# Another order of the start of a gated cross-attention and FP4 feed-forward kernel

## The edit

- Loads: the router comes first, on SyncE's queue instead of ScalarE's; both sequences of the first chunk and then the bias come before packed weights; the context comes before the scales of the down weights.
- W_q: VectorE sums its rows, and ScalarE computes sum - 256 * W_q in two instructions; the score weights' scale takes the factor -1/256 back out. The copy of the turned router goes from ScalarE to VectorE.
- The first two sequences are normalised by ScalarE (`Identity` with a scale and a shift that VectorE finds) instead of VectorE.
- `act` has three places instead of two (`s % ACT_RING` wherever `act` is indexed; not all shown).
- All engines' programs up to step 3 have another order: VectorE takes the statistics of sequence 1's second layer norm ahead of two weight splits, and the unpacking of pair 2 and the turn and statistics of sequence 2 ahead of the first activations; GpSimd takes both square roots of the second layer norm before pair 1. Step 1's up projection goes by halves as well, and a half starts on the high part of the activations, before its low part is there. Dummy matmuls (`warm`) are placed otherwise: 14, 2, 2, 4, 4 and 4 instead of 14 and 8.
- PSUM: turned tile 2 also goes to an accumulator bank, and the rotation of the banks is renumbered.

```diff
+    ACT_RING = 3
...
-    FIRST_STEPS = ((1, 1, 2, 3, 5, 6, 7, 9, 10, 10), (7, 8, 8, 9, 10, 11, 12, 14, 15, 15))
+    FIRST_STEPS = ((None, None, 2, 3, 5, 6, 7, 9, 10, 10), (7, 8, 8, 9, 10, 11, 12, 14, 15, 15))
...
 
         def tiles_after_gate(n):
+            if n == 2:
+                return [down_tile_of(2)]
             return [tile_of(n + 2)] if n > 1 and n + 2 < UNITS else []
 
         def tiles_after_up(n):
-            return [down_tile_of(2)] if n == 2 else []
+            return [tile_of(4)] if n == 2 else []
 
         def tiles_after_down(n):
             return [down_tile_of(n + 2)] if n % 2 == 1 and n > 1 and n + 2 < UNITS else []
...
+        for what, bank in ((("tile", 0), 3), (("tile", 1), 2), (("gate", 0), 0), (("up", 0), 1), (("gate", 1), 3),
+                           (("up", 1), 2)):
             place(what, bank)
 
 
-        a, b, c, d = 0, 2, 1, 3
+        a, b, c, d = 0, 1, 3, 2
         for s in range(2, UNITS, 2):
             place(("gate", s), a)
             for k in tiles_after_gate(s):
...
         def bank_of(kind, i):
-            if kind == "tile" and i in (3, 4):
-
-                return acc_ps[:, i - 3, :]
+            if kind == "tile" and 2 <= i <= 4:
+
+                return acc_ps[:, i % 2, :]
             return ring_ps[:, BANK[kind, i], :]
...
                     sp.dma_start(ctx_sb[h * SETS:(h + 1) * SETS, b0:b1, :], ctx_v[:, b0:b1, :]).then_inc(done, 16)
 
+            sp.dma_start(router_sb[:, :], router).then_inc(router_loaded, 16)
             load_x(0, 1, x_loaded[0])
+            load_x(1, 2, x_loaded[1])
             sp.dma_start(bq_sb[:, :], b_q.rearrange("(k p) -> p k", p=P),
                          allow_slow_non_contiguous=True).then_inc(small_loaded, 16)
             load_rows(0, 0, sp)
             load_down(0)
-            load_x(1, 2, x_loaded[1])
+            load_ctx(0, CB, ctx_loaded)
             sp.dma_start(down_scales_sb[:, :, :, :].rearrange("p a r b -> p a (r b)"),
                          scale_down).then_inc(down_scales_loaded, 16)
-            load_ctx(0, CB, ctx_loaded)
             for i in (1, 2):
                 for m in range(2):
                     load_rows(i, m, sp)
...
@@ -484,10 +488,11 @@
             scale_rows_of(0, 1)
             root_2(0)
             scale_down_of(0)
+            root_2(1)
             for i in range(2):
                 scale_rows_of(1, i)
-            root_2(1)
             scale_down_of(1)
+            root_1(CB)
             for i in range(2):
                 scale_rows_of(2, i)
             for c in range(CHUNKS):
...
-            sc.dma_start(router_sb[:, :], router).then_inc(router_loaded, 16)
...
                 sc.activation(x_sb[:, b, :], att_ps[:, b % CB, :], ACT.Copy).then_inc(x_copied, 1)
 
             def normalise(b):
                 q = b % CB
-                sc.wait_ge(shift_2_ready, b - CB + 1)
-                sc.wait_ge(ln2_turned, b - CB + 1)
+                sc.wait_ge(shift_2_ready, b + 1)
+                if b >= CB:
+                    sc.wait_ge(ln2_turned, b - CB + 1)
+                x_now = att_ps[:, q, :] if b < CB else x_sb[:, b, :]
                 for h in range(HALVES):
 
                     sc.activation(normed[:, q, h, :].rearrange("p (i j) -> p i j", i=2),
-                                  x_sb[:, b, h * D:(h + 1) * D].rearrange("p (j i) -> p i j", i=2), ACT.Identity,
+                                  x_now[:, h * D:(h + 1) * D].rearrange("p (j i) -> p i j", i=2), ACT.Identity,
                                   bias=shift_2[:, q, h:h + 1], scale=rstd_2[:, q, h:h + 1]).then_inc(normed_ready, 1)
...
             def square(s):
                 sc.wait_ge(gate_done, s + 1)
-                if s >= RING:
-                    sc.wait_ge(inter_lo, s - RING + 1)
-                sc.activation(act[:, s % RING, :], bank_of("gate", s), ACT.Square).then_inc(squared, 1)
+                if s >= ACT_RING:
+                    sc.wait_ge(inter_lo, s - ACT_RING + 1)
...
+            sc.wait_ge(wq_summed, 1)
+            for e in range(KT):
+                sc.activation(wq_sb[:, e, :], wq_sb[:, e, :], ACT.Identity, bias=wq_sum[:, e:e + 1],
+                              scale=-float(D)).then_inc(wq_centered, 1)
             x_t_out(0)
-            sc.wait_ge(router_turned, 1)
-            sc.activation(router_t[:, :, :], acc_ps[:, 0, 0:KT * SETS].rearrange("p (k n) -> p k n", k=KT),
-                          ACT.Copy).then_inc(router_copied, 1)
             sc.wait_ge(score_w_done, 1)
             sc.activation(score_w[:, :, :], acc_ps[:, 1, 0:KT * SETS].rearrange("p (k n) -> p k n", k=KT),
-                          ACT.Copy, scale=SCORE_SCALE).then_inc(score_w_copied, 1)
+                          ACT.Copy, scale=-SCORE_SCALE / D).then_inc(score_w_copied, 1)
+            x_t_out(1)
+            lead_out(0)
             compact(0)
-            sc.wait_ge(down_scales_loaded, 16)
-            sc.activation(scales_sb[:, :, 4:6, :].rearrange("p r a b -> p a r b"), down_scales_sb[:, :, :, :],
-                          ACT.Copy).then_inc(down_scales_placed, 1)
             sc.wait_ge(gates_loaded, 16 * 2)
             sc.activation(gates[:, :], gates_in[:, :], ACT.Tanh).then_inc(gates_ready, 1)
             sc.wait_ge(gates_ready, 1)
             sc.activation(half_gate[:, :], gates[:, :], ACT.Copy, scale=0.5).then_inc(gates_ready, 1)
-            x_t_out(1)
-            lead_out(0)
+            sc.wait_ge(down_scales_loaded, 16)
+            sc.activation(scales_sb[:, :, 4:6, :].rearrange("p r a b -> p a r b"), down_scales_sb[:, :, :, :],
+                          ACT.Copy).then_inc(down_scales_placed, 1)
             probs_out(0)
+            compact(1)
             lead_out(1)
-            compact(1)
             rows_high(0)
+            normalise(0)
+            probs_out(1)
+            ln2_high(0)
             rows_high(1)
-            ln2_high(0)
-            probs_out(1)
             x_out(0)
+            compact(2)
             down_tile_high(0)
-            compact(2)
+            normalise(1)
             ln2_high(1)
+            square(0)
             rows_high(2)
-            square(0)
             x_out(1)
+            tanh(0)
             square(1)
             rows_high(3)
-            tanh(0)
             tanh(1)
             for c in range(CHUNKS):
                 for n in range(UNITS):
...
             def inter_of(s):
                 dve.wait_ge(up_done, s + 1)
                 dve.wait_ge(gated, s + 1)
-                a = act[:, s % RING, :]
+                a = act[:, s % ACT_RING, :]
                 dve.tensor_tensor(a, a, bank_of("up", s), ALU.mult).then_inc(inter_done, 1)
 
-
             dve.wait_ge(wq_loaded, 16)
-            mark("wq_mean", dve.tensor_reduce(wq_mean[:, :], wq_sb[:, :, :], AXIS.X, ALU.add))
-            after("wq_mean")
-            mark("wq_mean_neg", dve.tensor_scalar(wq_mean_neg[:, :], wq_mean[:, :], -1.0 / D, None, ALU.mult))
-            after("wq_mean_neg")
-            for e in range(KT):
-                dve.tensor_scalar(wq_sb[:, e, :], wq_sb[:, e, :], wq_mean_neg[:, e:e + 1], None,
-                                  ALU.add).then_inc(wq_centered, 1)
+            dve.tensor_reduce(wq_sum[:, :], wq_sb[:, :, :], AXIS.X, ALU.add).then_inc(wq_summed, 1)
+            dve.wait_ge(router_turned, 1)
+            dve.tensor_copy(router_t[:, :, :],
+                            acc_ps[:, 0, 0:KT * SETS].rearrange("p (k n) -> p k n", k=KT)).then_inc(router_copied, 1)
             dve.wait_ge(iota_made, 1)
             dve.wait_ge(tokens_loaded, 16)
             dve.tensor_tensor(hits[:, :, :, :], tok_sb[:, :, :].rearrange("p h k -> p k h").unsqueeze(3)
@@ -904,7 +898,6 @@
             input_stats(0)
             input_variance(0)
             input_stats(1)
-            input_variance(1)
             dve.wait_ge(mask_made, 3)
             dve.tensor_scalar(allowed[:, :, :], allowed[:, :, :], 0.5, MASKED, ALU.is_lt, ALU.mult).then_inc(mask_made, 1)
             dve.wait_ge(mask_made, 4)
...
@@ -918,34 +911,37 @@
             find_lead(0)
             find_where(0)
             weigh(0)
+            input_variance(1)
             for stage in range(3):
                 unpack(0, stage)
             read_scores(1)
             find_top(1)
             find_lead(1)
-            find_where(1)
             update_stats(0)
             update_variance(0)
-            normalise(0)
+            find_where(1)
+            find_shift(0)
             weigh(1)
             rows_low(0)
             unpack(1, 0)
             unpack(1, 1)
             ln2_low(0)
-            unpack(1, 2)
-            rows_low(1)
-            down_tile_low(0)
             update_stats(1)
             update_variance(1)
-            normalise(1)
+            rows_low(1)
+            find_shift(1)
+            unpack(1, 2)
+            down_tile_low(0)
+            for stage in range(3):
+                unpack(2, stage)
             ln2_low(1)
```

(111 more changed lines are left out.)

1 line of the change is left out of this document (removed).

## The program it belongs to

```python
q = einsum('bsd,ed->bse', layernorm(x), W_q) + b_q
scores = einsum('bse,ne->bsn', q, desc_router) * scale      # masked, top 2, softmax -> weights
x = x + tanh(g_xattn) * einsum('bsn,bnd->bsd', weights, ctx)
t = layernorm(x)
gate, up = t @ Wg.T, t @ Wu.T                               # Wg, Wu, Wd = dequantised FP4
gelu = tanh(0.79788 * (gate + 0.044715 * gate ** 3)) * gate * 0.5 + gate * 0.5
x = x + tanh(g_ffn) * ((gelu * up) @ Wd.T)
```

## Baseline

| what | value |
|---|---|
| time, median of 3 runs | 326.53 us (325.35 to 328.2) |
| the profiled execution's own time | 325.74 us |
| its span | 323.9 us |
| TensorE busy | 308.0 us, 95% |
| VectorE busy | 221.6 us, 68% |
| ScalarE busy | 153.8 us, 47% |
| GpSimd busy | 128.8 us, 40% |

### Its profile

The page is one execution under the profiler, slowest core; times in us unless marked ns, Lnnn a source line. Parts: engine busy times, 40 slices in busy tenths (PEclk is TensorE's granted clock), DMA queues, the critical chain, the costliest instruction groups (busy, mean ns, idle before and its releaser), DMA issues.

```text
span 323.9 us, 4584 instructions
## 1 busy us (share of the span) xinstructions
PE 308.0 (95%) x1548; PEld 252.9 (78%) x1548; DVE 221.6 (68%) x464; ACT 153.8 (47%) x285; POOL 128.8 (40%) x124
## 2 busy tenths in 40 slices
PE   6768889999999999999999999999999999999994
PEld 4546678787778788788788887888788888888884
DVE  4876889899887469677566668669556555444444
ACT  2443646556556554355445454454464544444441
POOL 5342464455454323344333333334433333344220
PEclk9989999999999999999999999999999999999999
DMA  8990360001000020113000021110100001110001
GB/s 187 289 176 0 95 164 3 0 4 33 0 0 2 0 34 11 25 27 72 32 1 2 0 32 20 24 22 33 35 0 0 0 10 25 26 42 32 2 0 66
DMA packets 37719, 12.36 MB, mean 38 GB/s; under 512 B 30208, under 2 KB 35648, under 8 KB 37696
## 3 DMA queue, kind: packets, MB, share of 16 engines
q1 hardware_dynamic: 35024, 11.48, 16.0%
q10 hardware_dynamic: 2576, 0.59, 0.9%
q0 software_dynamic: 96, 0.01, 0.0%
HBM read 8.39 MB, written 2.10 MB: 32 GB/s over the span
## 4 chain that ended last, share of the span: by engine, by line
PE 73%; DVE 8%; issue 7%; POOL 6%; ACT 2%; DMA 2%; SPq 1%; POOLq 0%; DVEq 0%; ACTq 0%
PE ring_ps L1162 46%; PE acc_ps L1196 16%; PE acc_ps L1210 7%; POOL act_lo L468 3%; POOL w_nat L450 2%; DMA x_sb<-in_x_dram 2%; PE att_ps L1076 1%; DVE act L881 1%; PE att_ps L1118 1%; POOL w_nat L461 1%; PE ring_ps L1154 1%; DVE w_lo L854 1%; ACT act L604 1%; PE att_ps L1126 1%; POOL rstd L434 1%
## 5 line engine op out<-in xcount | busy, mean ns | idle before, releaser
L468 POOL TENSOR_TENSOR act_lo<-act,act_hi 128x512 fp32r<-128x512 f32 x63 | 81.4, 1293 | 134.6 <-ACT act_hi L615 130.9
L1162 PE MATMUL ring_ps<-xt_hi,w_hi 128*128 128x512 f32 (+1 forms) x262 | 105.2, 401 | 3.3 <-DVE w_lo L859 1.2
L1162 PE MATMUL ring_ps<-xt_lo,w_hi 128*128 128x512 f32 (+1 forms) x262 | 101.4, 387 | 0.0
L1162 PE MATMUL ring_ps<-xt_hi,w_lo 128*128 128x512 f32 (+1 forms) x262 | 101.3, 387 | 0.0
L604 ACT ACTIVATE act<-ring_ps 128x512 f32<-128x512 f32 x64 | 38.2, 596 | 96.7 <-PE ring_ps L1162 93.0
L875 DVE SCALAR_TENSOR_TENSOR act<-act,ring_ps 128x512 f32<-128x512 f32 x64 | 43.8, 684 | 47.6 <-ACT act L604 47.6
L881 DVE SCALAR_TENSOR_TENSOR act<-act,ring_ps 128x512 f32<-128x512 f32 x64 | 43.8, 685 | 30.8 <-ACT act L608 29.9
L1162 PEld LDWEIGHTS ring_ps<-xt_hi,w_hi 128*128 128x128 f32 x262 | 49.7, 190 | 15.1 <-issue 4.3
L1162 PEld LDWEIGHTS ring_ps<-xt_lo,w_hi 128*128 128x128 f32 x262 | 49.6, 189 | 10.3
L1162 PEld LDWEIGHTS ring_ps<-xt_hi,w_lo 128*128 128x128 f32 x262 | 49.8, 190 | 8.2
L608 ACT ACTIVATE act<-act 128x512 f32<-128x512 f32 x64 | 40.3, 631 | 21.3 <-DVE act L875 21.3
(11 more groups left out here) (110 smaller groups left out, 298.6 us busy)
## 6 DMA issues: line engine op xcount, KB each, us to landing
out_dram<-x_sb SPq DMA_DIRECT2D x8, 256.0 KB, 2.0
x_t<-in_x_dram SPq DMA_DIRECT2D x48, 32.0 KB, 2.1
w_nat<-w_nat SPq DMA_DIRECT2D x96, 16.0 KB, 1.9
x_sb<-in_x_dram SPq DMA_DIRECT2D x1, 1024.0 KB, 8.2
packed<-L_ffn_gate_W_packed_dram SPq DMA_DIRECT2D x3, 256.0 KB, 2.9
packed<-n_L_ffn_up_W_packed_dram SPq DMA_DIRECT2D x3, 256.0 KB, 3.2
packed<-L_ffn_down_W_packed_dram SPq DMA_DIRECT2D x6, 128.0 KB, 4.5
ctx_sb<-in_ctx_dram SPq DMA_DIRECT2D x2, 384.0 KB, 7.6
```

The lines of the kernel that those rows point to most:

```text
L468: pool.tensor_tensor(act_lo[:, s % RING, :], act[:, s % RING, :], act_hi[:, s % RING, :].bitcast(F32), ALU.subtract).then_inc(inter_lo, 1)
L1162: i = pe.matmul(into[:, tok], wt[:, n, w], xt[:, c % 2, k, tok], start=first, stop=(k, j) == last)
```

## A guess before measuring

TensorE sets the pace after the first 45 us, unchanged; only the start, a chain through all engines, can alter. Four terms there sum to 5.0 us, so 326.5 becomes 321.5 us, range 318.3 to 325.2.

## On the chip

The kernel now needs 1.5% less time.

The changed kernel takes 322.16 us (median of 4 runs, 320.25 to 322.58) against 326.58 us before (4 runs); the ratio is 0.9853, 95% interval 0.9826 to 0.9881. It is 4.4 us or 1.5% faster.

The account below looks back on a forecast made before the run.

Parts of the forecast that it names:

- Earlier loads and shorter centring: At the start, VectorE's 0.78 us wait for the second sequence goes and centring W_q takes it fewer steps: 0.8 us.
- Statistics ahead of the splits: Second sequence's statistics, at 24.92 us behind a weight split though its attention ends at 22.61 us, come first: 2.3 us.
- Starting on the high part: Projections of a half start on the high part instead of after the low part, at 29.06 us: 0.7 us.
- The wait of 1.22 us before step 3: TensorE's wait before 42.66 us shrinks through VectorE's earlier turn, unpacking and statistics and a third activation place: 1.2 us.
- Normalising on ScalarE: Instead of VectorE: adds one small instruction and frees about 1 us of VectorE; counted as nil.
- dummies that may raise the clock: More dummy matmuls may raise the granted clock, averaging 0.85 from 24 to 30 us; not counted.

## Review

### Why the prediction was right

The forecast was 321.5 us, and 322.16 us was measured: right in sign and size, and in the main in its place, the start; 1.92 of the 2.33 us by which the profile's last step is earlier are there at step 3. That the sum came so near is partly luck: one of its terms, 0.8 us, did not come in the profiled execution, a part counted as nil was worth more, and two costs were left out.

**The main cause.** In the start VectorE waits again and again for ScalarE, GpSimd and TensorE, and the new order shortens these waits: from the first scores to the third sequence's scores VectorE's idle time fell from 6.90 to 3.34 us, though it worked 0.86 us longer. That this comes from the later part of the change, and not from its loads, is shown by two kernels that have half of it: with everything from the first sequence's attention on changed, and the loads and first scores as before, the kernel took 322.84 us; with only the loads and first scores changed, 325.33 us; the kernel before took 326.63 us beside them. Inside the later part no single order bears the gain: with the second sequence's statistics put back behind two weight splits the changed kernel took 323.98 us, with normalising back on VectorE 324.17, with two places for activations 323.91, with projections waiting for the low part 323.28. These prices, 1.8, 2.0, 1.75 and 1.1 us, are each uncertain by more than a microsecond, and they add up to 6.7 us, more than the whole gain. The likely reading is that they overlap, so that one wait, when it comes back, undoes gains that need the others gone; no run puts two of them back together, so this is not shown.

**Earlier loads and shorter centring, 0.8 us forecast.** The forecast was that VectorE would no longer wait 0.78 us for the second sequence, and that the scores would come earlier for it. The wait did go: VectorE takes the statistics of that input at 7.44 us instead of 8.74. But in the profiled execution VectorE then waited 1.40 us for GpSimd's mask, which GpSimd makes behind its copy of the bias, and 1.04 us for the score matmuls, and the first scores were read 0.78 us later than before. The step that failed there is the premise that nothing else would hold the scores up: the bias was copied at 7.94 us instead of 4.92, and the score matmuls took 1.92 us instead of 1.08. Other executions with the same order of loads came out the other way: the kernel with only the loads and first scores changed read them 0.48 us earlier than before (9.92 us, bias at 7.48), and the changed kernel with the moved work put back 0.96 us earlier (9.44 us, bias at 7.00). With the bias loaded ahead of the second sequence the scores also came at 9.44 us, and the kernel's 321.81 us can't be told from 322.16. So the late bias alone doesn't explain the late scores, and the size of this term stays open: the loads and first scores alone gain 0.2%, with an interval that reaches no gain at all.

**Statistics ahead of the splits, 2.3 us forecast.** The stretch from the first sequence's statistics to the second's fell from 8.17 us (16.75 to 24.92) to 5.83 us (17.62 to 23.45), the 2.3 us of the forecast. The order put back cost 1.8 us. But other work now follows the statistics: from there to the second sequence's low part the changed kernel needs 6.24 us, where it had been 4.14; with the third pair's unpacking put back to its old place it was 4.72.

**Starting on the high part, 0.7 us forecast.** Undone, it cost 1.1 us in the median and 0.5 us in the trace, laid beside the trace of the kernel with eight more dummies, whose clock fell at almost the same time: about the size forecast.

**The wait of 1.22 us before step 3, 1.2 us forecast.** TensorE's wait for a weight split ahead of step 3's gate is gone, and step 3 gained 0.95 us on step 2 (a lead of 1.92 after 0.97 us). With two activation places ScalarE waited 0.73 us for GpSimd at step 2, and the kernel lost 1.75 us. The third place also gave 0.41 us at step 10, outside the start, where the forecast looked for nothing. For the other half of that term, VectorE's earlier turn, unpacking and statistics, no gain is shown: with these back in their old places the kernel took 322.78 us, and the stretch from the first scores to the third sequence's was 0.18 us longer than in the kernel with the loads and first scores as before, where both had the full clock (32.10 and 31.92 us).

**Normalising on ScalarE, counted as nil.** This term was mis-sized: put back on VectorE it cost 2.0 us. In the trace 0.69 us of that shows at the second sequence's low part; the rest came with a second stretch at half clock. That this stretch comes from the edit is not shown: of that kernel's six executions the one with the highest mean granted clock, 0.995, was the slowest (324.92 us).

**What was left out and took back the excess.** First, the unpacking that was moved ahead took 0.58 + 1.09 + 1.29 = 2.96 us beside GpSimd's scaling, where it had taken 0.25 + 0.36 + 0.55 = 1.16 us with GpSimd idle. Second, TensorE's clock fell to half from about 9 to 15 us, behind a wait of 1.35 us for the bias; from the first scores to the second sequence's statistics the changed kernel needed 12.27 us, and 11.13 us in the kernel with the loads and first scores as before, whose clock stayed full. The prediction spoke of dummies that may raise the clock and counted nothing. With eight more dummies in that wait the score matmuls took 1.06 us, the clock fell at 30 us instead, and the kernel took 322.60 us.

Open: about 2 us of the 4.4 us don't show as an earlier step in the two profiles. 1.07 us lies between the last store and the end of the span: it is 4.20 us in the profile of the kernel before and 3.1 to 3.2 us in each of the ten others, among them that of the kernel with only the loads and first scores changed, whose end is programmed as before. One profile can't say whether the longer end belongs to the kernel before or to that execution. The rest is the spread between executions. The granted clock doesn't explain it: twelve executions of the kernel before at 1.00 took 326.65 to 327.11 us, four at 0.995 only 325.17 to 325.26 us.

### What to carry to other kernels

Where no engine is full, draw up one engine's account, busy and idle, between two events that both kernels share: it tells a gain by less work from a gain by fewer waits. Which wait it was, only undoing single orders tells. Before a load is moved ahead, look at which small load it now overtakes and who waits for that one; and before a difference in one trace is put down to an edit, look whether another kernel without that edit shows it too. Work moved into an engine's waits is worth its length there, which may have grown beside another engine.

### What the runs showed of the hardware

- VectorE's unpacking of 128x384 int32 words beside GpSimd's multiply took 1.09 and 1.29 us instead of 0.36 and 0.55 us, while GpSimd's multiplies took 1.04 and 1.16 us, 1.03 and 1.05 us elsewhere in the start. The Trainium skill ("SBUF — State Buffer", section "SBUF: two separate sides") says that VectorE and GpSimd share one port pair as an exclusive lock, which a VectorE operation with two SBUF inputs needs against a GpSimd operation that reads SBUF. The trace agrees for the step with two inputs (1.29 for 0.55 us); the step with one input (1.09 for 0.36 us) would need it only in a two-port mode, and no profile here names the mode of an operation.
- The granted clock of TensorE went between 1.00 and 0.50 (2.4 and 1.2 GHz). In most of the profiled executions it fell once or twice in the start, behind a stretch with little TensorE work; in the kernel with the stretch ahead of the bias filled it fell behind a later one. Two executions had such stretches and no fall: one with TensorE busy for 0.74 of 2 us from 26 us on, one for 0.50 of 2 us from 36 us on. The Trainium skill ("TensorE: Matmul & The Clock Gate", section "What's actually happening") names two states of the gate, 1.2 and 2.4 GHz, and says that it is set by how busy TensorE has been recently. The traces agree as to the two levels. They don't settle the rest: in the kernel with two places for activations the clock stayed at 0.50 from 10 to 20 us, while TensorE was busy for all of it.
- The granted clock of a profile is not the whole of TensorE's speed. In the kernel with the second sequence's statistics put back it reads 1.00 from 8 to 12 us, but the eight score matmuls there took 1.92 us, as at 0.50 in the changed kernel, and 1.08 us in the kernel before. The duration of like matmuls has to be looked at beside it.
